# Rotary grouped attention: key rotation of the first head moved to GpSimd, the split of the shifts between VectorE and GpSimd, the place of the maximum's reduction and the order of tasks changed

**Profiler page.** The page is one execution under the profiler, slowest core; times in us unless marked ns, Lnnn a source line. Parts: engine busy times, 40 slices in busy tenths (PEclk is TensorE's granted clock), DMA queues, the critical chain, the costliest instruction groups (busy, mean ns, idle before and its releaser), DMA issues. The chain is left out here.

```text
span 3603.6 us, 64162 instructions
## 1 busy us (share of the span) xinstructions
PE 3319.3 (92%) x23332; PEld 2861.4 (79%) x23332; DVE 2291.6 (64%) x4549; ACT 2245.7 (62%) x5204; POOL 1545.9 (43%) x1568
## 2 busy tenths in 40 slices
PE   6868958999999999999799999888999999999989
PEld 5658957888889888888666666577899999999888
DVE  7976756766676676666777777534655555555544
ACT  3316746776777667776376676514777777777743
POOL 0012126765667666763220220112565555555534
PEclk8869978999999999999899999889999999999999
DMA  5206522110120021000200000213221121120011
GB/s 189 92 26 232 216 89 86 68 61 33 45 78 31 30 84 42 30 19 25 99 12 38 1 38 1 76 38 115 71 84 48 54 73 42 42 84 31 30 39 39
DMA packets 74458, 227.83 MB, mean 63 GB/s; under 512 B 7781, under 2 KB 29473, under 8 KB 69153
## 3 DMA queue, kind: packets, MB, share of 16 engines
q1 hardware_dynamic: 68288, 184.34, 14.3%
q0 software_dynamic: 3696, 37.68, 2.8%
q10 hardware_dynamic: 2160, 1.71, 0.2%
HBM read 178.60 MB, written 45.11 MB: 62 GB/s over the span
## 5 line engine op out<-in xcount | busy, mean ns | idle before, releaser
L1572 DVE SCALAR_TENSOR_TENSOR a_peak<-ps,a_k_rstd,a_peak 128x512 f32<-128x512 f32 (+1 forms) x768 | 575.9, 750 | 616.2 <-ACT a_ring L1317 610.2
L1196 PE MATMUL ps<-a_v_rows,a_ring 128*128 128x129 f32 (+1 forms) x7168 | 934.8, 275 | 7.6 <-ACT a_ring L1332 3.8
L1317 ACT ACTIVATE a_ring<-ps,a_k_rstd 128x512 f32<-128x512 f32 (+1 forms) x896 | 615.5, 688 | 493.9 <-PE ps L1186 453.6
L1196 PEld LDWEIGHTS ps<-a_v_rows,a_ring 128*128 128x128 f32 (+1 forms) x7168 | 877.8, 191 | 26.0 <-ACT a_ring L1332 9.2
L1438 POOL TENSOR_TENSOR a_ring<-a_ring,a_negb 128x512 f32<-128x512 f32 (+1 forms) x506 | 645.9, 1297 | 246.0 <-ACT a_negb L1326 236.9
L1332 ACT ACTIVATE a_ring<-a_ring 128x512 f32<-128x512 f32 (+1 forms) x896 | 562.6, 631 | 18.8 <-DVE a_ring L1589 13.3
L1184 PE MATMUL ps<-a_qt,a_kt 128*128 128x512 f32 (+1 forms) x896 | 422.6, 472 | 4.1 <-PEq L73 4.1
L1084 PE MATMUL ps<-a_wr,a_ct 128*128 128x256 f32 (+1 forms) x2496 | 383.6, 291 | 33.3 <-DVE a_k_rows L1520 14.7
L1084 PEld LDWEIGHTS ps<-a_wr,a_ct 128*128 128x128 f32 (+1 forms) x2496 | 347.5, 190 | 80.3 <-DVE a_k_rows L1520 24.0
L1186 PE MATMUL ps<-a_qt,a_kt 128*128 128x512 f32 (+1 forms) x896 | 356.0, 397 | 0.0
L1185 PE MATMUL ps<-a_qt,a_kt 128*128 128x512 f32 (+1 forms) x896 | 354.7, 396 | 0.0
(11 more groups left out here) (469 smaller groups left out, 6022.2 us busy)
## 6 DMA issues: line engine op xcount, KB each, us to landing
a_wr<-a_w SPq DMA_DIRECT2D x96, 512.0 KB, 4.5
a_w<-a_wr SPq DMA_DIRECT2D x32, 512.0 KB, 3.9
a_wr<-a_w SPq DMA_DIRECT2D x48, 256.0 KB, 3.4
a_ct<-ctx_hi SPq DMA_DIRECT2D x8, 1090.0 KB, 5.8
a_ct<-ctx_lo SPq DMA_DIRECT2D x8, 1090.0 KB, 8.0
f_we<-in_f_experts SPq DMA_DIRECT2D x8, 1088.0 KB, 8.8
ctx_hi<-a_ct SPq DMA_DIRECT2D x4, 1602.0 KB, 5.4
ctx_lo<-a_ct SPq DMA_DIRECT2D x4, 1602.0 KB, 9.3
```

Source lines behind the costliest of these rows:

```text
L1196: ins = pe.matmul(m.ps[:, 6 + i // 2, (i % 2) * 256:(i % 2) * 256 + VW], slot(n)[0:r, i * P:(i + 1) * P], v_rows[u // NG % 2][0:r, t, :], ...
L1317: act.activation(slot(n)[0:r, :], m.ps[0:r, SCORE_BANKS[n % 3], :], ACT.Copy, scale=k_rstd[0:r, g % 2, t:t + 1]).then_inc(kept, 1)
L1572: dve.scalar_tensor_tensor(out=peak[0:r, :], in0=m.ps[0:r, SCORE_BANKS[n % 3], :], scalar=k_rstd[0:r, u // NG % 2, t:t + 1], in1=(slot(n - ...
```

**Timings so far.**

- time, median of 3: 3603.59 us (3601.59 to 3605.38)
- the profiled execution: 3605.38 us, span 3603.6 us
- TensorE busy: 3319.3 us, 92%
- VectorE busy: 2291.6 us, 64%
- ScalarE busy: 2245.7 us, 62%
- GpSimd busy: 1545.9 us, 43%
- mean granted clock of TensorE: 0.959

**Reference program.**

```python
q = _rms_norm((draft_hidden @ Wq.T).reshape(bsz, draft_len, H, HD), q_norm_w).transpose(0, 2, 1, 3)
kv_in = jnp.concatenate([context_hidden, draft_hidden], axis=1)
k = _rms_norm((kv_in @ Wk.T).reshape(bsz, total_len, KVH, HD), k_norm_w).transpose(0, 2, 1, 3)
v = (kv_in @ Wv.T).reshape(bsz, total_len, KVH, HD).transpose(0, 2, 1, 3)
# _rope: freqs = pos * inv_freq (64 of them), x * cos + rotate_half(x) * sin
q = _rope(q, draft_position_ids)
k = _rope(k, full_position_ids)
scores = jnp.einsum('bhqd,bhkd->bhqk', q, repeat(k, 4)) / sqrt(128)
attn = jnp.einsum('bhqk,bhkd->bhqd', softmax(scores), repeat(v, 4))
return attn.transpose(0, 2, 1, 3).reshape(bsz, draft_len, H * HD) @ Wo.T
```

**Patch.** The keys' rotation of the first block (KR) is taken from VectorE to GpSimd. The angles RA are computed in ten steps and written into the two halves of `cs` itself, of which ScalarE then takes the sine in place (before: nine steps in two temporaries). In the second block VectorE shifts the odd tiles of a rotary unit (7 of 15) where it did 9 of 15; the last unit keeps its own rule. The negated maximum's reduction (MX) comes at its place among the tasks, behind the turn's `highest` and `shift`, where it was the first thing of the turn; this holds for both layers. The lists of turns put RA, RS, QR, KR, KX, N and W at other places, and the angles from the fourth step on one group later.

```diff
--- before.py
+++ after.py
...
1382.39 0.75 DVE L1572 -715,24 +715,24 ...
1382.39 0.75 DVE L1572
 
 GROUP_TURNS = {
     True: (
-        "QX1<", "MX1 KR6<", "NB1 KR7<", "Q0", "W0< PR0 GP4", "RS0 GP5", "Q1 GA4 GP6", "KX3< PX0 GA5 GP7 QN0",
-        "KV0 QN1 GA6 GP8", "OX0 KV1 QR0 RA0 GA7 GP9", "KV2 QR1 RA1 GA8 GP10", "KV3 QR2 RA2 GA9 GP11",
-        "KV4 KN0 QR3 W1 RA3 GA10 GP12", "KV5 RA4 GA11 GP13", "KV6 KR0 RA5 GA12 GP14", "KV7 KR1 RA6 GA13 GP15",
-        "MX0 KN1 GA14", "NB0 KV8 KR2 GA15", "QX0 KR3 RA7", "KV9 RA8", "KX0 KV10 N0", "KV11", "KX1 KN2 KV12",
-        "OX1 KR4 NZ0", "Y0 KR5", "KV13", "Y1", "KX2 KV14", "W2", "KN3 NX0",
+        "QX1<", "MX1 KR6<", "NB1 KR7<", "Q0 RA3", "RA4 PR0 GP4", "RA5 GP5", "Q1 RA6 GA4 GP6",
+        "KX3< RA7 PX0 GA5 GP7", "KV0 QN0 W1 RA8 GA6 GP8", "OX0 KV1 RA9 GA7 GP9", "KV2 QN1 RS0 RA0 GA8 GP10", "KV3 GA9 GP11",
+        "KV4 KN0 QR0 RA1 GA10 GP12", "KV5 QR1 GA11 GP13", "KV6 QR2 RA2 GA12 GP14", "KV7 QR3 GA13 GP15",
+        "MX0 KN1 KR0 GA14", "NB0 KV8 KR1 GA15", "QX0 KR2", "KV9 KR3", "KX0 KV10", "KV11 N0", "KV12",
+        "OX1 KX1 KN2", "Y0 NZ0", "KV13 KR4", "Y1 KR5", "KV14", "W2", "KX2 W0 KN3 NX0",
     ),
     False: (
-        "QX1<", "MX1", "NB1 KX2< KN3<", "Q0", "KX3< W0<", "", "Q1", "QN0", "OX0 KV0", "KV1 QN1", "KV2", "KV3 N0",
-        "KV4 KN0 W1", "KV5 QX0", "MX0 KV6 NZ0", "NB0", "KV7", "KX0 KV8", "KN1", "KV9", "KV10", "OX1 KX1", "Y0",
-        "KV11 KN2", "Y1", "KV12 W2 NX0",
+        "QX1<", "MX1", "NB1 KX2< KN3<", "Q0", "KX3<", "", "Q1", "QN0", "OX0 KV0 W1", "KV1 QN1", "KV2", "KV3 N0", "KV4 KN0",
+        "KV5 QX0", "MX0 KV6 NZ0", "NB0", "KV7", "KX0 KV8", "KN1", "KV9", "KV10", "OX1 KX1", "Y0",
+        "KV11 KN2", "Y1 W2", "KV12 W0 NX0",
     ),
 }
 
 FIRST_TASKS = {
     True: (
-        "GP0 V0 GP1 PR0 GP2 PX0 RA0 RA1 GP3 RA2 RA3 GA0 GA1 KV0 RA4 KV1 GA2 GA3 KV2 N0 RA5 KV3 NZ0 RA6 V1 KV4 NX0 "
-        "RA7 KV5 RA8 Q0 KV6 KN0 Q1 KV7 RS0 KR0 QN0 QN1 KR1 KN1 KV8 KX0 KR2 KV9 QR0 KR3 QR1 W1 KV10 KV11 KX1 QR2 KR4 QR3 "
-        "KN2 KV12 KR5 QX0 KV13 KV14 KX2 KR6 QX1 KN3 KR7 W0 KX3"
+        "GP0 V0 GP1 PR0 GP2 PX0 RA0 RA1 RA2 RA3 GA0 RA4 GA1 RA5 RA6 GA2 RA7 GP3 KV0 GA3 RA8 RA9 KV1 KV2 N0 KV3 "
+        "RS0 KN0 KV4 NZ0 KV5 V1 NX0 KR0 KV6 KV7 QN0 QN1 KR1 Q0 Q1 KX0 W1 KV8 KV9 KV10 KN1 QR0 QR1 KV11 KN2 QR2 "
+        "KV12 KN3 QR3 KV13 KR2 KV14 KR3 QX0 KR4 KR5 KR6 KR7 KX1 KX2 KX3 QX1 W0"
     ),
     False: (
         "N0 V0 KN0 NZ0 QN0 QN1 KV0 NX0 KV1 V1 KV2 KV3 Q0 Q1 KN1 KX0 KV4 KV5 KV6 KV7 KV8 KV9 KV10 KV11 W1 KN2 QX0 "
...
1382.39 0.75 DVE L1572 -757,7 +757,7 ...
1382.39 0.75 DVE L1572
     if kind in ("GP", "GA"):
         return g == 0
     if kind in NEXT_BATCH:
-        late = kind == "RS"
+        late = kind == "RS" or kind == "RA" and i >= 3
         return g % KVH == (KVH - 1 if late else KVH - 2) and g + KVH < GROUPS
     if kind in ("MX", "NB"):
         return g > 0 if i else g < GROUPS
...
1382.39 0.75 DVE L1572 -873,7 +873,7 ...
1382.39 0.75 DVE L1572
             u, t = divmod(n, KT)
             if u == UNITS - 1:
                 return t % 3 > 0
-            return t % 4 > 0 and t < KT - 2 if rope else t % 4 == 3
+            return t % 2 == 1 if rope else t % 4 == 3
 
         by_turn = [by_vector(n) for n in range(TURNS)]
         shifts = {v: list(itertools.accumulate(int(b == v) for b in by_turn)) for v in (False, True)}
...
1382.39 0.75 DVE L1572 -994,13 +994,13 ...
1382.39 0.75 DVE L1572
 
                     if not attend:
                         load_weights(KVH - 2, 0)
+                        sp.dma_start(qw[:, :], w["qw"].partition_broadcast(P)).then_inc(norm_in, 16)
+                        sp.dma_start(kw[:, :], w["kw"].partition_broadcast(P)).then_inc(norm_in, 16)
                         if rope:
                             sp.dma_start(invf[:, :], w["inv_freq"].partition_broadcast(P)).then_inc(norm_in, 16)
                             sp.wait_ge(zeroed, 1)
                             load_positions(0)
                         load_context(0, 0)
-                        sp.dma_start(qw[:, :], w["qw"].partition_broadcast(P)).then_inc(norm_in, 16)
-                        sp.dma_start(kw[:, :], w["kw"].partition_broadcast(P)).then_inc(norm_in, 16)
                         load_weights(KVH - 2, 1)
                         load_context(0, 1)
                         for k in (0, 1):
...
1382.39 0.75 DVE L1572 -1332,11 +1332,9 ...
1382.39 0.75 DVE L1572
                         act.activation(slot(n)[0:r, :], slot(n)[0:r, :], ACT.Exp).then_inc(exp_done, 1)
 
                     def RS(g, _i):
-                        if attend:
-                            act.wait_ge(k_ready, rotated_k[("KR", g - 1, 2 * len(KB) - 1)])
-                        for i, (angle, table) in enumerate(((ang, cs[:, 1, :, :]), (tmp, cs[:, 0, :, :]))):
+                        for i in range(2):
                             act.wait_ge(angles, 2 * (turn_of_batch(g) - 1) + i + 1)
-                            act.activation(table, angle, ACT.Sin).then_inc(tab_ok, 1)
+                            act.activation(cs[:, i, :, :], cs[:, i, :, :], ACT.Sin).then_inc(tab_ok, 1)
 
                     def end_high(k):
                         act.wait_ge(end_turned, k + 1)
...
1382.39 0.75 DVE L1572 -1454,9 +1452,7 ...
1382.39 0.75 DVE L1572
                             pool.memset(v_rows[i][:, :, HD:VW], 1.0).then_inc(zeroed, 1)
                         pool.memset(k_rows[:, CTILES - 1, :], 0.0).then_inc(zeroed, 1)
                         pool.memset(k_sq[:, :, :], 1.0).then_inc(zeroed, 1)
-                    does = {"N": N, "KN": KN, "QN": QN, "QR": QR, "GP": GP}
-                    if attend:
-                        does["KR"] = KR
+                    does = {"N": N, "KN": KN, "QN": QN, "KR": KR, "QR": QR, "GP": GP}
                     for n, turn in enumerate(turns):
                         s = n - SHIFT_LAG
                         if attend and 0 <= s < TURNS and not by_turn[s]:
...
1382.39 0.75 DVE L1572 -1519,25 +1515,6 ...
1382.39 0.75 DVE L1572
                         src = begin(("KV", g, t))
                         dve.tensor_tensor(k_rows[0:r, t, :], src[0:r, 0:HD], kw[0:r, :], ALU.mult)\
                            .then_inc(item_free, 1)
-
-                    def KR(g, i):
-
-                        c = i // 2
-                        t0, t1 = KB[c]
-                        n = t1 - t0
-                        rows = k_rows[:, t0:t1, :].rearrange("p n (i d) -> p n i d", i=2)
-                        bc, bs = (ring[:, RING - 1 - j, 0:n * HD].rearrange("p (n i d) -> p n i d", n=n, i=2)
-                                  for j in range(2))
-                        if i % 2:
-                            dve.tensor_tensor(rows[:, :, 0, :], bc[:, :, 0, :], bs[:, :, 1, :], ALU.subtract)
-                            step(dve.tensor_tensor(rows[:, :, 1, :], bc[:, :, 1, :], bs[:, :, 0, :], ALU.add))
-                            dve.engine_nop().then_inc(k_ready, 1)
-                            return
-                        dve.wait_ge(tab_ok, 2 * turn_of_batch(g))
-                        dve.wait_ge(item_free, number[("KV", g, t1 - 1)] + 1)
-                        dve.tensor_tensor(bs, rows, cs[:, 1, t0:t1, :].unsqueeze(2).to_broadcast([P, n, 2, half]), ALU.mult)
-                        step(dve.tensor_tensor(bc, rows, cs[:, 0, t0:t1, :].unsqueeze(2).to_broadcast([P, n, 2, half]),
-                                               ALU.mult))
 
                     def Q(g, q):
                         src = begin(("Q", g, q))
...
1382.39 0.75 DVE L1572 -1616,14 +1593,15 ...
1382.39 0.75 DVE L1572
 
                     def RA(g, i):
 
+                        if i == 3 and attend:
+                            dve.wait_ge(k_ready, rotated_k[("KR", g - 1, 2 * len(KB) - 1)])
                         c1 = 6.28125
                         c2 = float(np.float32(0.0019353071795864769))
                         c3 = 2 * np.pi - c1 - c2
                         magic = 12582912.0
                         PI = 3.1415925
+                        cos, sin = cs[:, 0, :, :], cs[:, 1, :, :]
                         if i == 0:
-                            if turn_of_batch(g) > 1:
-                                dve.wait_ge(tab_ok, 2 * (turn_of_batch(g) - 1))
                             step(dve.tensor_tensor(ang, pos_f[:, :].unsqueeze(2).to_broadcast([P, KT, half]),
                                                    invf[:, :].unsqueeze(1).to_broadcast([P, KT, half]), ALU.mult))
                         if i == 1:
...
1382.39 0.75 DVE L1572 -1631,16 +1609,17 ...
1382.39 0.75 DVE L1572
                         if i == 2:
                             step(dve.tensor_scalar(tmp, tmp, -magic, None, ALU.add))
                         if i in (3, 4, 5):
-                            step(dve.scalar_tensor_tensor(out=ang, in0=tmp, scalar=-(c1, c2, c3)[i - 3],
-                                                          in1=ang, op0=ALU.mult, op1=ALU.add))
```

(19 more changed lines are left out.)

**After the run.** The edit cost 1.4% of the run time.

The changed kernel takes 3654.12 us (median of 3 runs, 3651.76 to 3655.61) where the kernel before takes 3603.59 us: 1.014 times as long, 95% interval 1.0116 to 1.0163, or 50.5 us more.

The account below looks back on a forecast made before the run. The prediction took TensorE to set the pace in the rotary layer's steady part, 2.3 us a turn, with VectorE and GpSimd waiting for others. Its sum was 3603.6 + 7 + 10 + 6 - 6 = 3620 us, range 3601 to 3645.

Parts of the forecast that it names:

- the sign: Whole kernel: predicted slower, at 3620 us against 3603.6, with chances 0.75 slower, 0.14 within 0.2%, 0.11 faster.
- TensorE's wait for the spreading of the maximum: Both layers: the later maximum's reduction costs 0.1 to 0.2 us on some 50 units, +6 us.
- 2.8 us from the scores to the reduction's end: VectorE, behind a turn's scores: 0.69 + 0.75 + 0.68 + 0.69 = 2.8 us until the maximum's reduction ends.
- about when TensorE comes: Maximum's spreading: the reduction ends about when TensorE comes to spread it, after transposes, values and the next scores.
- GpSimd's backlog: Rotary layer's steady part: backlog of 5 us exceeds two turns, stalling exponentials, then TensorE, in 15 groups: +10 us.
- 23.5 us of work in eight turns: GpSimd, turns 12 to 19: rotations 16.4 us, four shifts 5.1 us and two small norms, against 18.4 us available.
- the 0.7 us that the prediction took: Rotary layer's steady part: TensorE's stall per group from GpSimd's backlog, about 0.7 us in each of 15 groups.
- The first block: First stage: four key rotations on GpSimd add 16 us there; earlier angles give back most of it, +7 us.
- The relief: Three batch changes: fewer VectorE instructions and angles away from the key products give back perhaps 6 us.

**Why the prediction was wrong: the sign was right, one large term was missing and another was taken for a small one.**

The prediction said 3620 us, 16 us slower; the kernel takes 3654 us, 50.5 us slower. Two steps failed. It left the move of the next key and value weights out of its sum, which cost about 29 us, and it put 6 us on TensorE's wait for the spreading of the maximum, which came to about 35 us by the traces. The causes, each with its run:

- **The weights, about 29 us, not in the prediction at all.** It passed over the move of W0, the split of the next key and value weights, from turn 4 of the next group to the turn right behind W2, the split of the output weights. All splits share one staging buffer, so W0's load starts only when W2 is done; ScalarE, which works in order, stood 5.3 us for it, TensorE stopped for 3.6 us and then ran at a granted clock of 0.50 for 8.5 us. With W0 alone put back the changed kernel took 3624.7 us instead of 3654.1 (29 us, or 32 us when each is counted from the kernel before beside it). It happens only four times in the whole kernel, so it hardly shows in the totals of the page. Of such a stop the Trainium skill says ("TensorE: Matmul & The Clock Gate", Part 1) that the throttled clock is the default and that activity releases it; the trace agrees, with 0.50 behind the stop and 1.00 over the same stretch where W0 came early.

- **TensorE's spreading of the maximum waits for VectorE, forecast at 6 us.** There are two waits on one instruction. One is for the reduction that makes what it spreads; moved behind the running maximum and a shift, it alone, made in the kernel before, costs 21 us (3627.1 against 3605.9). The other is for the last VectorE shift that still reads the bank it overwrites; the new split gives VectorE the shift of tile 13, the last but one of a unit, in the turn just before, and this alone costs 26 us (3629.5 against 3603.1). They overlap: in the changed kernel the reduction and the shift sit one behind the other, and the turn is 1.0 us late where 0.4 or 0.78 us were lost singly, 28 times in the rotary layer, and 0.22 us late some 30 times in the other. So putting the reduction first brought back only 12 us of the changed kernel's time (3642.2). The prediction had the first wait, with 2.8 us from the scores to the reduction's end, and judged that this comes "about when TensorE comes". The 2.8 us were right (2.7 us in group 5), but TensorE was there 0.73 us earlier. It did not have the second wait, although it stands in the code of the spreading.

- **GpSimd's backlog, forecast at 10 us over 15 groups.** The sum, 23.5 us of work in eight turns of 2.3 us, was near: in group 4 of the changed kernel GpSimd worked without a gap of over 0.2 us from the first query rotation, at 878.5, to the end of the last of these key rotations, at 901.4 us, and that last one, a task of turn 19, was done 1.5 us after TensorE had begun its last score product of turn 21. But 5.1 us of backlog less the 4.6 us of two turns is 0.5 us and not the 0.7 us that the prediction took, and in most groups TensorE lost nothing by it. The lag hit TensorE in three groups only, those in which ScalarE also loads the sine's table, at turn 20 with about 2.2 us each by the traces, some 7 us; the two table loads of 1.28 us and the sines of 1.90 us themselves, now at turn 10, add about 1.5 us each at turn 12. Together that is some 11 us, so the size of 10 us was met by another course than the one described. The limit is real and near: in the kernel with the reduction first and the weights early, one more shift per unit on GpSimd, with the wait for tile 13 removed by it, made the kernel 15 us slower (3631.3 against 3615.8), TensorE now waiting for rotated keys.

- **The first block, forecast at +7 us, came out at +2.2 us.** From its start to the first score product it took 62.5 us before and 64.7 us after; over all traces it took 60.8 to 62.5 us with the keys rotated by VectorE and 64.7 to 67.2 us with GpSimd, so the loss is 2 to 4 us. The two kernels reach the second block at nearly the same time (0.4 us apart) only because the changed one entered the first block 2.6 us earlier. The mechanism was as forecast: the rotation is longer on GpSimd, the angles are no longer interleaved with other tasks, and the first sine starts at 498.4 us instead of 518.2, which gives most of the loss back.

- **The relief, forecast at 6 us, was about 30 us.** With the reduction first and the weights early the kernel is 10 us above the kernel before and still carries the 26 us of tile 13, the 11 us of the backlog and the sines and 2 us of the first block; so the rest of the change gives back an estimated 26 + 11 + 2 - 10 = 29 us. By the traces most of it is turn 22, 1.0 to 2.2 us in nearly every group. There the kernel before turned four tiles of keys and then waited 0.36 us for VectorE before its next key product; the changed kernel turns these keys one turn later, while it waits for VectorE anyway, and its wait before the output product behind that fell from 12.3 to 6.2 us in 15 times. Angles are not made in this turn in either kernel. That the place of the transposes is the cause is read from the traces; no run changed it alone.

With the weights put back the changed kernel took 3624.7 us, near the 3620 us of the prediction. That is luck: its terms were +7, +10, +6 and -6 us, and the traces and runs give about +2, +11, +35 and -30 us.

The weights and the reduction are nearly separate losses: put back alone they brought 29.4 us (weights) and 11.9 us (reduction), 41.3 us together, and both at once brought 38.3 us. What stays is 10 us over the kernel before.

**What to carry to other kernels.**

When a shared buffer or a shared bank moves hands between engines, look up every wait of the consumer, not only the one for its data: here the spreading waited for its input and for the last reader of the bank it overwrites, and moving one shift by two tiles cost as much as moving its producer. A task that is moved must be read together with what it waits for on each engine: a load through a single staging buffer is not issued sooner than its predecessor lets go, so its consumer belongs as many turns behind as the load takes (here over 4 us, two turns), or an engine that works in order stands still with all that is behind it. And the balance between two engines by their totals says little; count the work in the fullest turns, and check which engine's last piece somebody waits for.

**What the runs showed of the hardware that was not expected.**

The wait of 3.6 us on TensorE was paid for again by the clock: from 614.0 to 622.5 us the granted clock was 0.50 and a score product took 0.78 us by the timeline instead of 0.48. Turn 1 of group 1 lost 4.6 us, turns 2 and 3 together another 3.8, of which 1.0 is the spreading's wait. Behind the other three stops for the weights the granted clock fell likewise, to means of 0.56 to 0.59 over the next 8 to 10 us. The shorter waits of up to 1 us at the spreadings did nothing of the kind: over one and a half groups of steady work with such waits, the granted clock stayed at full speed.

```profile
890.00:1000.00 110.00, 106.90 (x777) 97.28 (x778) 64.79 (x116) 77.15 (x192) 80.90 (x83) 1.00 0.11 39
```
